# Values of a target-attention kernel in packets of 25600 bytes, crossed two items at once on 64 rows and 64 columns

## The diff under test

Each batch's values lie on two partitions, with 100 items (25600 bytes) each, so a round has two tiles of 64 batches. A tile is worked through in two halves of 50 items ("units"), so there are still four units a round. Up to the first tile of the third last round a tile is loaded whole; behind it by halves, in packets of 12800 bytes. A matmul covers two items (128 value columns against 64 columns of `spread`) on 64 rows; the two row groups hold different batches and have a PSUM bank each. Of each product only the two diagonal blocks are used, and `pick` takes them out. Both numbers of cross matmuls, per unit and in all, stay as they were. `place_weights` has two matmuls instead of four, and the exponentials two instructions a round instead of four.

```diff
     CI = L // CHUNKS
 
-    PARTS = 4
-    RT = 4
-    TB = P // PARTS
-    LI = L // PARTS
+
+    PARTS = 2
+    TILES = 2
+    HALVES = 2
+    RT = TILES * HALVES
+    TI = L // PARTS
+    LI = TI // HALVES
+    GROUPS = 2
+    TB = 32
+    TP = P // GROUPS
 
     PI = 30
 
-    COLS = 4
+
+    PAIR = 2
+    COLS = 2
     KEY_BUFS = 2
...
+    HALVED = TILES * (ROUNDS - 3) + 1
...
-        value_sb = [sb(f"value{t}", [P, LI * D]) for t in range(RT)]
+        value_sb = [sb(f"value{t}", [P, TI * D]) for t in range(TILES)]
...
-        exps_sb = sb("exps_sb", [P, PARTS, RT, LI])
+        exps_sb = sb("exps_sb", [P, PARTS, TILES, TI])
         weight_sum = sb("weight_sum", [P, 1])
         weights = sb("weights", [P, RT, LI])
         spread = sb("spread", [P, SPREAD_BUFS, LI, TB])
         recip = sb("recip", [P, 1])
         credit = sb("credit", [P, 4])
-        crossed = sb("crossed", [P, 2, D])
+        crossed = sb("crossed", [P, TILES, GROUPS, PAIR, D])
         mixed = sb("mixed", [D, P])
...
+        own_tile = sb("own_tile", [P, TP])
         own = sb("own", [P, TB])
-        fold = sb("fold", [P, TB])
+        fold_tile = sb("fold_tile", [P, TP])
+
+        fold = sb("fold", [P, PAIR, TB])
...
         query, placed_ps = ps("query"), ps("placed_ps")
-        cross = [ps("cross0"), ps("cross1")]
-        mixed_ps, out_ps = ps("mixed_ps"), ps("out_ps")
-        turn = [ps("turn0"), ps("turn1")]
+
+        cross = [[ps(f"cross{t}{g}") for g in range(GROUPS)] for t in range(TILES)]
+        mixed_ps = ps("mixed_ps")
+        out_ps = mixed_ps[:, P:P + D]
+
+        turn = [cross[TILES - 1][GROUPS - 1], ps("turn1")]
 
...
-            def load_values(r, t, first):
-                free_values(r, t, first)
-                sp.dma_start(value_sb[t][:, :], values_v[r, t * TB:(t + 1) * TB, :, :]).then_inc(values_in[t], 16)
-                if t == RT - 1:
-
+            def last_unit_whole(u):
+                if u == RT - 1:
                     for rest in rest_in:
                         sp.sem_inc(rest, 16)
 
+            def load_values(r, t, first=False):
+                u = HALVES * t + 1
+                free_values(r, u, first)
+                sp.dma_start(value_sb[t][:, :], values_v[r, t * TP:(t + 1) * TP, :, :]).then_inc(values_in[u - 1], 16)
+                sp.sem_inc(values_in[u], 16)
+                last_unit_whole(u)
+
+            def load_unit(r, u):
+                t, h = divmod(u, HALVES)
+                free_values(r, u, False)
+                sp.dma_start(value_sb[t][:, h * LI * D:(h + 1) * LI * D],
+                             values_v[r, t * TP:(t + 1) * TP, :, h * LI * D:(h + 1) * LI * D]).then_inc(values_in[u], 16)
+                last_unit_whole(u)
+
             def between(r, first=False):
 
-                load_values(r, 2, first)
-                load_values(r, 3, first)
-                load_values(r + 1, 0, False)
-                load_values(r + 1, 1, False)
+                load_values(r, 1, first)
+                load_values(r + 1, 0)
 
...
             load_key_chunks(last, 1)
-            between(last - 2)
-            load_values(last - 1, 2, False)
-            load_values(last - 1, 3, False)
-            for t in range(RT - 1):
-                load_values(last, t, False)
+
+            for n in range(HALVED, TILES * ROUNDS):
+                for u in range(HALVES * (n % TILES), HALVES * (n % TILES + 1)):
+                    if n < TILES * ROUNDS - 1 or u < RT - 1:
+                        load_unit(n // TILES, u)
             free_values(last, RT - 1, False)
             pieces_in = [values_in[RT - 1]] + rest_in
             for n, (i0, i1) in enumerate(VALUE_PIECES):
-                sp.dma_start(value_sb[RT - 1][:, i0 * D:i1 * D],
-                             values_v[last, (RT - 1) * TB:, :, i0 * D:i1 * D]).then_inc(pieces_in[n], 16)
+                sp.dma_start(value_sb[TILES - 1][:, (LI + i0) * D:(LI + i1) * D],
+                             values_v[last, (TILES - 1) * TP:, :, (LI + i0) * D:(LI + i1) * D]).then_inc(pieces_in[n], 16)
 
...
-                for t in range(RT):
-                    p0, p1 = t * TB, (t + 1) * TB
+                for t in range(TILES):
+                    p0, p1 = t * TP, (t + 1) * TP
                     nc.scalar.activation(exps_sb[p0:p1, :, t, :],
...
             def evacuate(r, t, first):
-                act.wait_ge(cross_ready, RT * r + t + 1)
-                if not (first and t < 2):
-                    act.wait_ge(picked, RT * r + t - 1)
-                nc.scalar.copy(crossed[:, t % 2, :], cross[t % 2][:, 0:D]).then_inc(cross_copied, 1)
+                act.wait_ge(cross_ready, RT * r + HALVES * (t + 1))
+                if not first:
+                    act.wait_ge(picked, TILES * (r - 1) + t + 1)
+                for g in range(GROUPS):
+                    last = nc.scalar.copy(crossed[:, t, g, :, :].rearrange("p e d -> p (e d)"),
+                                          cross[t][g][:, 0:PAIR * D])
+                last.then_inc(cross_copied, 1)
 
             def copy_mixed(r):
-                act.wait_ge(picked, RT * (r + 1))
+                act.wait_ge(picked, TILES * (r + 1))
                 nc.scalar.copy(mixed[:, :], mixed_ps[0:D, 0:P]).then_inc(mixed_copied, 1)
 
...
             def body(r, first, left):
                 if left == 2:
                     stage_target(r + 2, target_t[:, bass.ds((r + 2 - DIRECT) * P, P)], False)
-                evacuate(r, 0, first)
                 if left == 2:
                     copy_query(r + 2, False)
                 if left:
                     exps(r + 1, False)
-                evacuate(r, 1, first)
+                evacuate(r, 0, first)
                 if left:
                     copy_weights(r + 1, False)
                 if left == 2:
                     cast_mask(r + 2, raw_mask(r + 2), False)
-                evacuate(r, 2, first)
-                evacuate(r, 3, first)
+                evacuate(r, 1, first)
                 copy_mixed(r)
                 store_out(r, first)
 
...
-            def cross_products(r, t):
-                n = RT * r + t
-                pe.wait_ge(spread_ready[t], r + 1)
-                pe.wait_ge(values_in[t], 16 * (r + 1))
-                pe.wait_ge(cross_copied, n + 1)
-                for k, (i0, i1) in enumerate(VALUE_PIECES if t == RT - 1 else [(0, LI)]):
+            def cross_products(r, u):
+                t, h = divmod(u, HALVES)
+                pe.wait_ge(spread_ready[u], r + 1)
+                pe.wait_ge(values_in[HALVES * t], 16 * (r + 1))
+                if h:
+                    pe.wait_ge(values_in[u], 16 * (r + 1))
+                else:
+                    pe.wait_ge(cross_copied, TILES * r + t + 1)
+
+                pe.sem_inc(unit_begun, 1)
+                for k, (i0, i1) in enumerate(VALUE_PIECES if u == RT - 1 else [(0, LI)]):
                     if k:
                         pe.wait_ge(rest_in[k - 1], 16 * (r + 1))
-                    for i in range(i0, i1):
-                        q = i % COLS * TB
-                        last = nc.tensor.matmul(cross[t % 2][q:q + TB, 0:D], spread[:, t % SPREAD_BUFS, i, :],
-                                                value_sb[t][:, i * D:(i + 1) * D], start=(i < COLS),
-                                                stop=(i >= LI - COLS))
+                        pe.sem_inc(unit_begun, 1)
+                    for i in range(i0, i1, PAIR):
+                        j = i // PAIR
+                        q = j % COLS * PAIR * TB
+                        for g in range(GROUPS):
+                            p0, p1 = g * TP, (g + 1) * TP
+                            last = nc.tensor.matmul(
+                                cross[t][g][q:q + PAIR * TB, 0:PAIR * D],
+                                spread[p0:p1, u % SPREAD_BUFS, i:i + PAIR, :].rearrange("p i c -> p (i c)"),
+                                value_sb[t][p0:p1, (h * LI + i) * D:(h * LI + i + PAIR) * D],
+                                start=(h == 0 and j < COLS), stop=(h == HALVES - 1 and j >= LI // PAIR - COLS))
                 last.then_inc(cross_ready, 1)
 
             def pick(r, t):
-                pe.wait_ge(cross_copied, RT * r + t + 3)
+
+                pe.wait_ge(cross_copied, TILES * r + t + 3)
                 if t == 0:
                     pe.wait_ge(mixed_copied, r + 1)
-                nc.tensor.matmul(mixed_ps[0:D, t * TB:(t + 1) * TB], crossed[:, t % 2, :], fold[:, :],
-                                 start=True, stop=True).then_inc(picked, 1)
+
+                    pe.wait_ge(out_copied, r + 2)
+                for g in range(GROUPS):
+                    c0 = t * TP + g * TB
+                    for e in range(PAIR):
+                        last = nc.tensor.matmul(mixed_ps[0:D, c0:c0 + TB], crossed[:, t, g, e, :], fold[:, e, :],
+                                                start=(e == 0), stop=(e == PAIR - 1))
+                last.then_inc(picked, 1)
 
```

(68 more changed lines are left out.)

## The computation

```python
B, L, D = 2048, 200, 64
q = target_key @ W_target.T
k = einsum('bld,ed->ble', item_keys, W_item)
v = einsum('bld,ed->ble', item_values, W_value)
scores = einsum('bd,bld->bl', q, k) / sqrt(D)
scores = scores + -1e8 * (1.0 - mask)
w = softmax(scores, axis=1)
return einsum('bl,bld->bd', w, v)
```

## Where the time went without the edit

| what | value |
|---|---|
| time, median of 3 runs | 505.6 us (505.59 to 505.81) |
| the profiled execution's own time | 505.7 us |
| its span | 503.9 us |
| busy: VectorE, GpSimd | 392.7 us (78%), 308.6 us (61%) |
| busy: TensorE matmul, weight load | 223.5 us (44%), 194.9 us (39%) |
| DMA moved, mean rate | 212.54 MB, 422 GB/s over the span |
| share of the 16 DMA engines, queue of keys and values | 98.4% |
| granted TensorE clock, mean | 0.762 of full speed |
| chain that ended last | DMA 60%, VectorE 18%, GpSimd 8%, TensorE 3% |

### One profiled run, no edit

One profiled execution on the slowest core, in us unless ns is written; L12 is line 12 of the kernel. 1 busy time (PEld: TensorE's weight loads), 2 busy tenths in 40 slices (PEclk: granted clock), 3 DMA queues, 4 the chain that ended last, 5 costly groups with the idle time before them and its releaser, 6 DMA issues.

```text
span 503.9 us, 15308 instructions
## 1 busy us (share of the span) xinstructions
PE 223.5 (44%) x6759; PEld 194.9 (39%) x6759; DVE 392.7 (78%) x129; ACT 79.9 (16%) x295; POOL 308.6 (61%) x99
## 2 busy tenths in 40 slices
PE   0212564453535525454354434525254263541667
PEld 0111553452525415443353434415253153441556
DVE  1699999694976949689495995949769499959832
ACT  1012021212020121210212012120201212130120
POOL 1608597583946739387492965839468396666710
PEclk9999998587875868668595675957658585695898
DMA  8999999999999999999999999999999999999995
GB/s 344 433 439 455 387 425 461 398 462 398 451 435 401 466 394 457 412 420 467 391 456 404 430 471 390 457 404 446 455 387 457 405 438 424 425 434 424 426 427 214
DMA packets 15127, 212.54 MB, mean 422 GB/s; under 512 B 3824, under 2 KB 3984, under 8 KB 4496
## 3 DMA queue, kind: packets, MB, share of 16 engines
q1 hardware_dynamic: 12608, 211.77, 98.4%
q10 hardware_dynamic: 2512, 0.69, 0.6%
HBM read 211.93 MB, written 0.52 MB: 422 GB/s over the span
## 4 chain that ended last, share of the span: by engine, by line
DMA 60%; DVE 18%; issue 10%; POOL 8%; PE 3%; ACT 0%; ACTq 0%; SPq 0%; POOLq 0%; DVEq 0%
DMA key<-in_r_item_keys 43%; DMA value<-in_r_item_values 14%; DVE dots L302 10%; DVE key L297 8%; POOL key L225 7%; DMA value<-in_r_target_key 3%; PE cross L545 2%; POOL spread L248 1%; PE placed_ps L530 1%; PE query L499 0%; PE mixed_ps L554 0%; PE out_ps L561 0%; ACT out_sb L425 0%; ACT target_r L374 0%; ACTq L360 0%
## 5 line engine op out<-in xcount | busy, mean ns | idle before, releaser
L297 DVE TENSOR_TENSOR key<-key,query 128x4480 f32<-128x4480 f32 x32 | 154.1, 4816 | 88.4 <-DMA key<-in_r_item_keys 74.2
L302 DVE TENSOR_REDUCE dots<-key 128x100 f32<-128x6400 f32 x32 | 218.2, 6820 | 1.1
L225 POOL TENSOR_TENSOR key<-key,query_sb 128x1920 f32<-128x1920 f32 x32 | 135.9, 4267 | 127.2 <-DMA key<-in_r_item_keys 111.9
L248 POOL TENSOR_TENSOR spread<-weights,own 128x1600 f32<-128x1600 f32 x60 | 171.9, 2885 | 44.3 <-PE cross L545 44.3
L545 PE MATMUL cross<-value,spread 128*32 128x64 f32 x6400 | 137.4, 255 | 105.8 <-issue 75.7
L545 PEld LDWEIGHTS cross<-value,spread 128*32 128x32 f32 x6400 | 125.8, 133 | 118.0 <-issue 114.5
L530 PE MATMUL placed_ps<-exps_sb,place 128*128 128x200 f32 x136 | 48.4, 532 | 101.3 <-ACT exps_sb L395 101.3
L530 PEld LDWEIGHTS placed_ps<-exps_sb,place 128*128 128x128 f32 x136 | 40.0, 313 | 103.5 <-ACT exps_sb L395 93.7
L395 ACT ACTIVATE exps_sb<-scores,shift 32x200 f32<-32x200 f32 x64 | 29.4, 459 | 100.9 <-DVE recip L290 92.9
L413 ACT COPY crossed<-cross 128x64 f32<-128x64 f32 x64 | 13.6, 212 | 152.0 <-PE cross L545 150.0
L499 PE MATMUL query<-w_query,target_r 64*128 64x64 f32 x36 | 8.6, 324 | 49.0 <-DVE key L297 38.8
(11 more groups left out here) (33 smaller groups left out, 40.0 us busy)
## 6 DMA issues: line engine op xcount, KB each, us to landing
value<-in_r_item_values SPq DMA_DIRECT2D x63, 1600.0 KB, 27.3
key<-in_r_item_keys SPq DMA_DIRECT2D x13, 6400.0 KB, 37.6
key<-in_r_item_keys SPq DMA_DIRECT2D x6, 3200.0 KB, 34.0
mask_raw<-in_r_mask SPq DMA_DIRECT2D x1, 1600.0 KB, 21.5
value<-in_r_item_values SPq DMA_DIRECT2D x1, 768.0 KB, 11.6
out<-out_sb ACTq DMA_DIRECT2D x16, 32.0 KB, 16.7
value<-in_r_item_values SPq DMA_DIRECT2D x1, 512.0 KB, 12.3
value<-in_r_target_key SPq DMA_DIRECT2D x1, 384.0 KB, 21.3
```

The lines of the kernel that those rows point to most:

```text
L225: nc.gpsimd.tensor_tensor(items, items, query_sb[:, :].unsqueeze(1).to_broadcast([P, PI, D]), ALU.mult).then_inc(first_multiplied, 1)
L248: nc.gpsimd.tensor_tensor(spread[:, t % SPREAD_BUFS, :, :], weights[:, t, :].unsqueeze(2).to_broadcast([P, LI, TB]), own[:, :].unsqueeze(1 ...
L297: nc.vector.tensor_tensor(key_sb[b][:, i0 + PI:i1, :], key_sb[b][:, i0 + PI:i1, :], query[:, 0:D].unsqueeze(1).to_broadcast([P, CI - PI, D ...
L302: nc.vector.tensor_reduce(out=dots[:, i0:i1], in_=key_sb[b][:, i0:i1, :], axis=AX.X, op=ALU.add).then_inc(summed, 1)
```

## A guess before measuring

The prediction took the DMA engines to set the pace in mid-kernel, with TensorE working without a pause at the end. 505.6 - 3.6 (fewer packets) + 2 (TensorE at the end) = 504.0 us, range 501.3 to 507.0.

## Timing with the edit

Change in run time: +1.3%.

The changed kernel takes 511.85 us (median of 6 runs, 511.11 to 516.97) against 505.65 us (6 runs, 505.57 to 505.87) before: ratio 1.0134, 95% interval 1.0094 to 1.0175. It is slower by about 6.2 us, and the profiled execution shows the same 6.2 us (span 510.1 against 503.9 us).

The account below looks back on a forecast made before the run.

Parts of the forecast that it names:

- The DMA sets the pace in mid-kernel, and larger packets speed it up: Mid-kernel: DMA share about 1 in every window; half the packets, at about 16 ns each, save 3.6 us.
- A unit grows from 1.6 us to 2.7 to 3.2, at half clock to about 5.5: TensorE: a unit's 100 passes each stream 128 columns, not 64; 1.6 us becomes 2.7 to 3.2, half clock about 5.5.
- In mid-kernel that fits behind the DMA: Mid-kernel: 64 units grow 1.1 to 2.5 us each, hidden because TensorE is idle for half the span.
- At the end it costs 2 us: Kernel end: four units cost 1.1 to 1.6 us more each, placing returns up to 1.3, copies and picks add 0.4.
- The way to the other side: Rates differ by where keys and values lie, nothing saved, longer end units stand alone: 508 us; slower given 0.25.

## Looking back

### Why the prediction was wrong

The forecast was 504.0 us (range 501.3 to 507.0), from 3.6 us saved by larger packets and 2 us lost to TensorE at the end; measured were 511.85 us. The main cause of the loss is TensorE's doubled streaming, which keeps it at work for 38.9 of the last 43.0 us, where it had 26.3 of 35.5. With all but a few matmuls streaming 64 instead of 128 columns (the second item's product left out), and all else as changed, the kernel takes 504.43 us, 7.4 us less and 1.3 us under the kernel before. A unit below is a run of 100 passes of TensorE, a quarter of a round.

Point by point:

- *The DMA sets the pace in mid-kernel, and larger packets speed it up.* Right in kind, off in size. Dividing GB/s by the DMA share gave a cost of 16 ns a packet and 3.6 us (216 packets fewer on each engine at 16 ns are 3.5). With TensorE's work kept short, large packets against small ones gave 1.9 us (504.43 against 506.35 us), 0.138 us a round, 8.6 ns a packet. By their own durations in the traces two packets of 12800 bytes (481 ns each) take 13 ns more than one of 25600 bytes (949 ns), whether it holds keys or values. In the changed kernel itself a round fell from 30.56 to 30.41 us. The rates were read from windows of 3 us with shares of two digits, and the difference of 2.5% between windows was put down to the packet alone. The page "DMA: Bandwidth & Descriptors" of the Trainium skill (section "Why small descriptors are slow (HBM only)") names a fixed overhead of about 3 cycles for each packet. A cost for each packet is what the trace shows too, at the sizes just given.
- *A unit grows from 1.6 us to 2.7 to 3.2, at half clock to about 5.5.* Right: 3.0, and 5.4 to 5.8 us.
- *In mid-kernel that fits behind the DMA.* Right over the ten rounds from the fourth to the thirteenth: the DMA share stayed at 1, with 32 us more of TensorE's time in them.
- *At the end it costs 2 us.* This step failed, and with it the forecast. It took the tail that was on the path before (placing the weights and the last two units) and added two units. Its terms do not even add up to 2: four units at 1.1 to 1.6 us are 4.4 to 6.4, less 1.3 for placing, plus 0.4 for copies and picks, makes 3.5 to 5.5 us, and so a time of 505.5 to 507.5 us. The larger error is the number of units. The values of the last two rounds come without keys between them, a round's worth in some 15 us, while a round of wide units takes TensorE 14 to 15 us of work, with its waits for other engines on top. From the third unit of round 13 on (the rounds count from 0 to 15), ten units stand one behind the other. Most have 1.4 us more at full clock, the first 2.7 at half clock, 14.8 us together; the two placings give back 2.5 us, and the rest adds 0.3. That is 12.6 us more work, of which only 5.1 us went into idle time and 7.5 us into length. The sum for a backlog has to start where the engine last had a real pause (6.9 us, ahead of 462.9 us), not where the chain of the kernel before happens to turn to that engine.
- *The way to the other side* (nothing saved, longer units at the end, 508 us) had the right place but kept the same small price for the end, which its own terms would have put at 509 to 511 us. With the 1.8 us that were saved, the end cost 6.2 + 1.8 = 8.0 us.
- *What was not named:* the fourth spread of a round (GpSimd's expanding of the weights for one unit) now waits for TensorE's second unit of the same round, which holds up GpSimd's multiplication of the keys and so VectorE, by 5.0 us each at 427 and 457 us. The chain that ended last runs over these two engines from 449.66 to 482.94 us. Moving that spread behind a multiplication brought the last exponentials forward by 3.6 us, and the time only by 1.2 us, since TensorE had its own work until 1.4 us before them. Both delays come from the longer units, and TensorE's own work alone suffices for 5.0 of the 6.2 us: that is what is left with the spread moved.

It was tested whether the cause lies instead in tiles that land whole, fewer releases, longer picks and copies: they are all in the kernel of 504.43 us. How the 7.4 us divide between the units of rounds 0 to 13 and those of the last two rounds is open: the kernels made for that had pauses in which TensorE, by the trace, waited for instructions (see the end), and against a control with the same unrolling they gave 2.3 and 2.6 us.

### What to carry to other kernels

An engine with half its time idle was hidden here only while the transfers kept their spacing. Where one kind of transfer ends and the other comes twice as densely, at the end of a pipeline above all, compare the engine's work for a unit with the new spacing, and sum its work from its last real pause to the end. A saving of about a hundredth of a microsecond for a packet is real, but here it is worth 2 us in all; a scheme that computes twice what is used has to be paid where nothing hides it.

### What the runs showed of the hardware

- Taking two of TensorE's rounds out of a hardware loop (400 cross passes each) cost 4.2 us with the work unchanged (516.06 against 511.85 us), with seven more instruction packets of 16 KB. It showed as pauses in the middle of a run of matmuls, of up to 1.7 us there and up to 3.9 us in a kernel with half the columns in those rounds. Each pause of 0.38 us or more ended 2.3 to 2.5 us after an instruction packet started. The values took 80% of the DMA engines' time then (485 to 500 us); whether that makes the pauses long was not tried. The Trainium skill's page "Runtime: NRT & Kernel Launch" (section "Instruction fetch mechanics") has instructions fetched in blocks while the current ones run, mostly hidden, and calls full unrolling preferable where possible. Here the loop was the faster form, and the measurement decides.
- 100 passes of 128 columns on four tiles of 64x64 take 3.0 us, 30 ns each, though the trace gives one alone 269 ns; with 64 columns 1.83 us. The weight placing of the kernel before, on the whole array, takes 1.62 us for 8 passes of 200 columns, 1.0 ns a column; here it is 0.23 ns a column. So several passes are under way at once, though the runs do not tell which of the four tiles overlap. The Trainium skill's page "TensorEngine Tiling (Array Packing)" (section "Key Properties") says that different tiles can execute in parallel, and the trace agrees as far as it shows such an overlap. With tiles and number of passes unchanged, twice the columns brought 1.83 to 3.0 us. Against the kernel before (four tiles of 128x32, 64 columns) it was 1.6 to 3.0 us.
